# Start, codebook, snapshot and stage-boundary re-ordering in a one-core attention and feed-forward kernel

## What was changed

- `a2` has two buffers; `keep_a2(s)` waits for `block_12(s - 2)`, and comes ahead of `last_q(s - 1)` on ScalarE.
- `b12` and the differences `tt` have two buffers, used in turn by the four groups; ScalarE's copies of the differences (`x_differences`) are a function of their own, placed after a weight split.
- TensorE runs 6 matmuls on a tile of ones before the condition matrices arrive and 13 more while the mixing matrix is built; ScalarE makes one small copy before its first work.
- The first products wait for the parts of groups that they read, not for whole groups; in step 0 the order of p5 and p6 is exchanged.
- The codebook preparation is cut in three: `code_steps` ahead of the groups, `code_order` in step 1, `code_scales` in step 2. `lora` and `normalised` go from step 0 to steps 3 and 4, `first_level` to step 5; steps 1 to 4 do no level, and six steps (8, 17, 26, 35, 44, 53) do two instead of two steps (20, 40), the second later in the step.
- The stores of the value steps are issued in another order. The first values of the last stage have a third buffer (`vb_first`), their load is issued in the last value step, and `shift`, `invert`, `transpose_p(1)`, `split_o(0)` and `low_o` come up to a step earlier.

```diff
-    return 0 if s < 1 or s > 61 else 2 if s in (20, 40) else 1
+    return 0 if s < 5 or s > 61 else 2 if s in (8, 17, 26, 35, 44, 53) else 1
...
-        b12, tt = sqst[:, 0, :], {j: sqst[:, j, :] for j in (1, 2, 3, 4)}
+        b12 = (sqst[:, 0, :], snap[:, 2, :])
+        tt = ({j: sqst[:, j, :] for j in (1, 2, 3, 4)},
+              {j: qreg[:, 1536 + j * 512:2048 + j * 512] for j in (1, 2, 3, 4)})
...
-        a1, a2, a3 = (snap[:, i, :] for i in range(3))
+        a1, a3, a2 = snap[:, 0, :], snap[:, 2, :], (snap[:, 1, :], snap[:, 3, :])
...
+        vb_first = qreg[:, 3072:4096].rearrange("p (t n) -> p t n", t=TC)
...
                 if s == N_ST - 1:
                     sp.wait_ge(w_eff_done, 2)
                     load_wo(1)
+                    load_v(1)
...
-            for c in (11, 12, 21, 22):
-                sp.wait_ge(v_stored[c], 16 * N_V)
-            load_v(1)
...
             for b in range(STEPS):
                 c, p = b // NP, b % NP
+                if b == 1:
+                    for c in (11, 12, 21, 22):
+                        sp.wait_ge(v_stored[c], 16 * N_V)
...
+            def warm_up(count):
+                for _ in range(count):
+                    pe.matmul(bank[7][:, 0:P], rqk[:, 0:P], rqk[:, 0:P], start=True, stop=True)
+            pe.wait_ge(warm_ready, 1)
+            warm_up(6)
...
             ins.then_inc(mix_raw, 1)
+            warm_up(13)
...
             def p1(s):
                 if s < 2:
-                    pe.wait_ge(x_act, 8 * (s + 1))
-                    pe.wait_ge(x_dve, 14 * (s + 1))
+                    pe.wait_ge(x_act, 8 * s + 5)
+                    pe.wait_ge(x_dve, 14 * s + 9)
...
             for s in range(N_QK):
-                p6(s)
-                p5(s)
                 if s == 0:
+                    p5(s)
+                    p6(s)
                     mix(3)
                 else:
+                    p6(s)
+                    p5(s)
                     scores_lo(s - 1)
+                if s == 4:
+                    pe.wait_ge(kept_hi, 3)
+                    lora(1)
                 p7(s)
                 p1(s + 1)
                 p2(s + 1)
-                if s == 0:
+                if s == 3:
                     pe.wait_ge(ld_quant[0], 48)
+                    pe.wait_ge(kept_lo, 3)
                     lora(0)
-                    lora(1)
...
             def keep_a2(s):
                 act.wait_ge(p_done[6], s + 1)
-                if s >= 1:
-                    act.wait_ge(c12_done, s)
+                if s >= 2:
+                    act.wait_ge(c12_done, s - 1)
...
                 else:
+                    keep_a2(s)
                     last_q(s - 1)
-                    keep_a2(s)
...
-                if g >= 1:
-                    dve.wait_ge(t_lo, 4 * g)
+                if g >= 2:
+                    dve.wait_ge(t_lo, 4 * (g - 1))
...
             for s in range(N_QK):
                 h = s // 2
                 if s >= 1:
                     block_12(s - 1)
-                if s == 1:
+                if s == 5:
                     first_level(0)
-                for _ in range(levels_qk(s)):
+                if levels_qk(s):
                     level(0, taken)
                     taken += 1
...
+                if s == 4:
+                    normalised(1)
...
+                if s == 3:
+                    normalised(0)
                 if s >= 1:
                     keep_scores(s - 1, False)
+                if s == 1:
+                    code_order(NCODE // 2)
+                if s == 2:
+                    code_scales()
+                if levels_qk(s) == 2:
+                    level(0, taken)
+                    taken += 1
...
                 if s == 0:
                     low_qk(4, 1)
                     low_qk(1, 1)
-                    prepare_code()
-                    normalised(0)
-                    normalised(1)
...
                 if u == 30:
-                    invert(0)
                     transpose_p(0)
+                    low_o()
                 if u == 31:
-                    low_o()
+                    transpose_p(1)
```

More of the change, by code:

```diff
@@ L99, in build @@
         ident = sb("ident", [P, P])
-        ones = sb("ones", [P, P])
+        ones = sb("ones", [P, C])
         rqk = sb("rqk", [P, NT * C])
@@ L125, in build @@
         wraw = sb("wraw", [P, 2048])
-        snap = sb("snap", [P, 3, 512])
+        snap = sb("snap", [P, 4, 512])
         qreg = sb("qreg", [P, 4096])
@@ L164, in build @@
         qm = qreg[:, 3072:4096]
-        la = (accr[0:RANK, 1536:2048], accr[0:RANK, 3072:3584])
-        lbt = (accr[0:RANK, 3584:4096], accr[0:RANK, 3584:4096])
+        la = (qreg[0:RANK, 3072:3584], accr[0:RANK, 3072:3584])
+        lbt = (qreg[0:RANK, 3584:4096], accr[0:RANK, 3584:4096])
         s_v = qreg[:, 0:2048]
@@ L204, in bank_c, with values @@
             return bank[6 - 4 * (s % 2)]
+        def values(b):
+            return vb_first if b == 1 else vb[b % 2]
         def pv_bank(b, h):
@@ L230, in build @@
         iota_done = sem("iota_done")
+        warm_ready = sem("warm_ready")
         const_done = sem("const_done")
@@ L357, in _ @@
             sp.wait_ge(mixed, 4 * KI)
+            sp.wait_ge(t_lo, 16)
             sp.dma_start(qv[0], w2[:, 0:1024]).then_inc(ld_quant[0], 16)
@@ L418, in load_v @@
                 c, p = b // NP, b % NP
-                sp.dma_start(vb[b % 2], v_spill[p, c * TC:(c + 1) * TC].rearrange("t p n -> p t n"))\
+                sp.dma_start(values(b), v_spill[p, c * TC:(c + 1) * TC].rearrange("t p n -> p t n"))\
                   .then_inc(ld_v[b % 2], 16)
@@ L440, in _ @@
                     for c in (11, 12, 21, 22):
-                        sp.wait_ge(v_stored[c], 16 * 4)
+                        sp.wait_ge(v_stored[c], 16 * 8)
                     load_v(0)
@@ L446, in _ @@
                     load_wo(1)
-                store_v(s, 11, c11_done)
+                    load_v(1)
+                if s == N_QK:
+                    store_v(s, 11, c11_done)
+                store_v(s, 22, c22_done)
+                if s + 1 < N_ST:
+                    store_v(s + 1, 11, c11_done)
                 store_v(s, 21, c21_done)
-                store_v(s, 22, c22_done)
                 store_v(s, 12, c12_done)
@@ L571, in p2 @@
                 weights(s, 2)
+                if s < 2:
+                    pe.wait_ge(x_act, 8 * s + 8)
+                    pe.wait_ge(x_dve, 14 * s + 13)
                 if s >= 2:
@@ L578, in p6 @@
                 if s < 2:
-                    pe.wait_ge(t_lo, 8 * (s + 1))
+                    pe.wait_ge(t_lo, 8 * s + 7)
                 pe.wait_ge(a1_kept, s + 1)
@@ L584, in p5 @@
                 weights(s, 5)
+                if s < 2:
+                    pe.wait_ge(w_lo[6], 1)
+                    pe.wait_ge(t_lo, 8 * s + 5)
                 if s >= 2:
@@ L590, in p7 @@
                 weights(s, 7)
+                if s < 2:
+                    pe.wait_ge(t_lo, 8 * s + 6)
                 pe.wait_ge(a2_kept, s + 1)
@@ L595, in p4 @@
                 weights(s, 4)
+                if s < 2:
+                    pe.wait_ge(t_lo, 8 * s + 8)
                 pe.wait_ge(a3_kept, s + 1)
@@ L606, in scores_lo @@
                 pe.wait_ge(c21_done, s + 1)
-                if s == 0:
+                if s == 3:
                     pe.wait_ge(lora_used, 1)
-                else:
+                elif s >= 1:
                     pe.wait_ge(kept_lo, s)
@@ L677, in pv @@
                 for t in range(TC):
-                    ins = pe.matmul(pv_bank(b, h)[:, t * P:(t + 1) * P], vb[b % 2][:, t, h * DH:(h + 1) * DH],
+                    ins = pe.matmul(pv_bank(b, h)[:, t * P:(t + 1) * P], values(b)[:, t, h * DH:(h + 1) * DH],
                                     pt[:, b % 2, h, t, :], start=True, stop=True)
@@ L805, in _ @@
             act.dma_start(idx_i[:, :], cond_idx).then_inc(ld_cond, 16)
-            act.dma_start(vec[:, :, :], vecs).then_inc(ld_vec, 16)
             act.dma_start(cb[:, :], codebook).then_inc(ld_code, 16)
             act.dma_start(sl[:, :], scale_log).then_inc(ld_code, 16)
+            act.dma_start(vec[:, :, :], vecs).then_inc(ld_vec, 16)
+            act.wait_ge(const_done, 1)
+            act.activation(qn[:, 0:1], ones[:, 0:1], ACT.Copy)
             def split_qk(g, h):
@@ L862, in x_blocks @@
                 act.wait_ge(mixed, 4 * g + 2)
-                if g >= 1:
-                    act.wait_ge(x_dve, 7 * (g - 1) + 4)
-                act.activation(b12, mix_bank(g, 1)[:, :], ACT.Copy).then_inc(x_act, 1)
+                if g >= 2:
+                    act.wait_ge(x_dve, 7 * (g - 2) + 4)
+                act.activation(b12[g % 2], mix_bank(g, 1)[:, :], ACT.Copy).then_inc(x_act, 1)
                 act.wait_ge(mixed, 4 * g + 3)
@@ L869, in x_blocks, with x_differences @@
                 act.activation(xs_hi[:, 1, kt, cols], mix_bank(g, 3)[:, :], ACT.Copy).then_inc(x_act, 1)
```

(86 more changed lines are left out.)

11 lines of the change are left out of this document (2 added, 9 removed).

## What the kernel has to compute

```python
w  = weights[condition]                                   # x: (64, 32, 512)
h  = einsum('bct,bcd->bdt', x, w)                         # condition mixing
q, k, v = h @ Wq + bq, h @ Wk + bk, h @ Wv + bv           # 512 -> 32 heads x 128
q, k = rms_norm(q, gq), rms_norm(k, gk)
x = x + softmax(q k^T / sqrt(128)) v @ Wo + bo            # sequence of 32, batch 64
# second block: codebook-quantised weight with a LoRA term, then 8 low-rank experts
n     = (weight + lora_delta) / exp(scale_log)
idx   = searchsorted(thresholds, n)                       # 64 codes
w_eff = codebook[idx] * exp(scale_log) + lora_delta
y = x @ w_eff.T
x = x + experts(y)                                        # softmax router, rank 16
```

## Where the time went without the edit

| what | value |
|---|---|
| median of three runs | 1653.35 us (1653.0 to 1655.25) |
| profiled execution, own time | 1652.45 us |
| its span | 1650.6 us |
| TensorE matmuls busy | 1593.6 us (97%), 9360 matmuls |
| VectorE busy | 1193.5 us (72%) |
| ScalarE busy | 713.6 us (43%) |
| GpSimd busy | 734.7 us (45%) |
| share of the chain that ended last on TensorE | 86% |
| mean granted TensorE clock | 0.988 |

### Its profile

The page is one execution under the profiler, slowest core; times in us unless marked ns, Lnnn a source line. Parts: engine busy times, 40 slices in busy tenths (PEclk is TensorE's granted clock), DMA queues, the critical chain, the costliest instruction groups (busy, mean ns, idle before and its releaser), DMA issues.

```text
span 1650.6 us, 24851 instructions
## 1 busy us (share of the span) xinstructions
PE 1593.6 (97%) x9360; PEld 1406.0 (85%) x9360; DVE 1193.5 (72%) x1848; ACT 713.6 (43%) x1199; POOL 734.7 (45%) x530
## 2 busy tenths in 40 slices
PE   6699999999999999999999999997999999999998
PEld 6588888888888888887999999996888888888886
DVE  5678888888888888887388888885566566566553
ACT  5466666566665666665323333333332221221220
POOL 5256666666666666665334444442442111111100
PEclk9899999999999999999999999998999999999999
DMA  3011101111011110111334444354454333333321
GB/s 132 32 39 39 33 26 39 39 40 38 21 39 39 39 39 20 39 39 39 108 117 129 128 128 128 128 161 136 152 172 153 90 103 114 90 103 114 90 92 37
DMA packets 105863, 133.95 MB, mean 81 GB/s; under 512 B 6016, under 2 KB 88064, under 8 KB 105232
## 3 DMA queue, kind: packets, MB, share of 16 engines
q1 hardware_dynamic: 105280, 132.23, 24.8%
q10 hardware_dynamic: 464, 0.13, 0.0%
HBM read 86.20 MB, written 46.14 MB: 80 GB/s over the span
## 4 chain that ended last, share of the span: by engine, by line
PE 86%; DVE 7%; DMA 3%; issue 1%; ACT 1%; POOL 1%; SPq 0%; DVEq 0%; ACTq 0%
PE bank L536 35%; PE bank L723 21%; PE bank L545 13%; PE bank L678 7%; PE bank L624 3%; PE bank L612 3%; DMA v_spill<-vo 2%; DVE qreg L1316 1%; DVE accr L1317 1%; PE bank L778 1%; PE bank L761 1%; POOL xs_lo L1129 1%; DVE sqst L1377 1%; DVE qreg L1317 0%; PE bank L521 0%
## 5 line engine op out<-in xcount | busy, mean ns | idle before, releaser
L536 PE MATMUL bank<-xs_hi,wa 128*128 128x512 f32 x1792 | 587.9, 397 | 15.8 <-ACT snap L888 8.1
L1139 POOL TENSOR_TENSOR accr<-accr,sqst 128x512 f32<-128x512 f32 x248 | 362.6, 1467 | 229.2 <-ACT sqst L911 179.1
L536 PEld LDWEIGHTS bank<-xs_hi,wa 128*128 128x128 f32 x1792 | 338.7, 189 | 84.9 <-ACT snap L888 8.9
L536 PE MATMUL bank<-xs_lo,wa 128*128 128x512 f32 x896 | 350.9, 392 | 0.0
L545 PE MATMUL bank<-wv,xs_hi 128*128 128x256 f32 x1792 | 327.2, 285 | 6.4 <-ACT snap L890 4.1
L723 PE MATMUL bank<-ot,wo_main 128*128 128x512 f32 x1344 | 320.4, 394 | 0.0
L723 PEld LDWEIGHTS bank<-ot,wo_main 128*128 128x128 f32 x1344 | 249.0, 189 | 49.2
L545 PEld LDWEIGHTS bank<-wv,xs_hi 128*128 128x128 f32 x1792 | 281.7, 193 | 10.2 <-ACT snap L890 5.5
L545 PE MATMUL bank<-wv,xs_lo 128*128 128x256 f32 x896 | 254.7, 284 | 0.0
L1529 DVE SCALAR_TENSOR_TENSOR ot<-bank,vec,ot 128x512 fp32r<-128x512 f32 x128 | 95.4, 751 | 191.3 <-ACT ot L1034 183.4
L1339 DVE COPY sqst<-bank 32x128 f32<-32x128 f32 x512 | 147.0, 287 | 109.4 <-PE bank L624 98.5
(11 more groups left out here) (171 smaller groups left out, 1889.5 us busy)
## 6 DMA issues: line engine op xcount, KB each, us to landing
sqst<-v_spill SPq DMA_DIRECT2D x64, 512.0 KB, 3.9
wraw<-in_wqk SPq DMA_DIRECT2D x32, 512.0 KB, 3.5
v_spill<-vo SPq DMA_DIRECT2D x64, 256.0 KB, 2.5
v_spill<-sqst SPq DMA_DIRECT2D x64, 256.0 KB, 2.2
score_spill<-sqst SPq DMA_DIRECT2D x32, 256.0 KB, 2.0
wraw<-in_wv SPq DMA_DIRECT2D x16, 512.0 KB, 5.6
wraw<-score_spill SPq DMA_DIRECT2D x16, 512.0 KB, 5.4
accr<-in_wo SPq DMA_DIRECT2D x16, 512.0 KB, 4.7
```

Source lines behind the costliest of these rows:

```text
L536: ins = pe.matmul(dst[:, :], wa[:, col:col + P], xpart[:, j - 1, kt, n * CH:(n + 1) * CH], start=(first and k == 0), stop=(k == 5), skip_g ...
L1139: pool.tensor_tensor(a, a, sq_slot(count), ALU.add).then_inc(acc_done, 1)
```

## A guess before measuring

TensorE, busy for 97% of the span, bounds the kernel, so only its 57 us without a matmul and its half clock can be won: 1653.35 - 23 - 1.6 - 8.8 - 3 = 1617 us, 8 times in 10 between 1607 and 1629.

## On the chip

Change in run time: -2.3%.

The changed kernel takes 1616.55 us (median of four runs, 1615.28 to 1616.64), the kernel before 1653.43 us beside it. The ratio is 0.9773 (95% interval 0.9756 to 0.979), 37 us less. The profiled execution took 1615.28 us, with a span of 1613.7 us; the other three took 1616.50 to 1616.64 us.

The account below looks back on a forecast made before the run.

Parts of the forecast that it names:

- the start: First stretch of the kernel: with two buffers GpSimd's groups follow each other, 23 us won, and 1.6 more for half clock.
- The point from which TensorE runs without a gap: At the start: this point comes at 46 us, some friction included, instead of 69.05 us.
- the half clock behind it: Behind the start: the first 24 matmuls take 7.06 us where 5.46 is usual; 1.6 us won.
- the codebook work and `normalised` could take the place of four levels: Codebook preparation and `normalised` leave the start's path for the place of the four levels steps 1 to 4 no longer do.
- The second `a2` buffer: Takes most of the 4.1 us of short waits on that snapshot, say 3 us.
- Six double levels: Six instead of two may cost a little, about what `keep_a2` gives in the query steps; no term in the sum.
- The passage to the last stage: Loading the second pair of values in the last value step removes a wait and half clock: 8.8 us.
- 6.8 us wait for the second pair of values: At the passage to the last stage: TensorE's wait for values loaded only after all stores goes, 6.8 us.
- 2.0 us of half clock behind it: At the passage to the last stage: the 16 matmuls behind the wait take 3.78 us instead of 1.78; this goes.

Follow-up runs that it names:

- a kernel with the same start: The changed kernel with the stores of the value steps in the old order (11, 21, 22, 12 of one step): 1616.68 us, ratio 0.9779 to the kernel before.

## Looking back

### Why the prediction was right, and which of its steps were wrong

The forecast was 1617 us and the kernel took 1616.55 us, but the sum was right only because its misses cancelled.

**The main cause: the start, forecast 24.6 us, measured 25.6 us at the first upper scores and 22.8 us once TensorE has done the same work in both kernels.** The point from which TensorE runs without a gap was forecast at 46 us instead of 69.05; it came at 45.06, and the half clock behind it (24 matmuls in 7.06 us instead of 5.46) went too. The experiments split the 22.8 us. With codebook preparation, LoRA and `normalised` back in step 0, on top of single difference buffers (1628.18 us; the same kernel also has one edit at the passage to the last stage, told below), TensorE had lost another 10.4 us by the fourth upper scores: in VectorE's queue this work stood ahead of `block_12(0)`, and TensorE waited 7.6 us for it, as in the kernel before; 1.5 us were a wait for the LoRA weights, which the trace of before does not have. That is the largest part. Single difference buffers alone cost 7.0 us (the kernel took 1623.14 us), since GpSimd's groups start 7.5 to 9.1 us apart instead of 6. The 19 extra calls for TensorE are worth 0.1 us (1617.24 us without them). 1.35 us of the profiled run's gain is chance: the array was faster early on, and a kernel with the same start did not have that. Some 4 us are left for the finer waits and the order of the first products; these were not taken apart.

**A term left out: the LoRA products were moved, not removed.** The prediction counted the start's gain at a point which both LoRA products preceded in the kernel before and follow in the changed one. They take TensorE 1.12 us each there, and the two steps that hold them are 2.75 us longer than the same steps before, with TensorE without a matmul for 0.11 us. So the gain fell from 25.6 to 22.8 us by the fourth step; with LoRA back in step 0 the 2.75 us were not lost. That the codebook work and `normalised` could take the place of four levels at next to no cost, as the prediction had it, is borne out by the same 0.11 us.

**The second `a2` buffer: the wrong place.** The prediction put 3 us on it, for short waits that the trace of before shows in the value steps, and next to nothing in the query steps. The value steps gained 5.5 us, yet going back to one `a2` buffer lost only 0.4 us there, and going back to the old order of the stores 0.15 us until value step 26 (1616.68 us in all). What gained the 5.5 us stays open: either of the two may be enough by itself, but both undone together was not tried. In the query steps the buffer carries the rest of the change: with one buffer, and `keep_a2` behind `last_q` again, the kernel took 1633.61 us, 17 us more. TensorE stalled for the snapshot three times in the first steps (7.1 us lost) and in each of the six steps with two levels (12.6 us lost). The second buffer lets VectorE be late with one step without holding TensorE.

**Six double levels "may cost a little": they gained.** Each of the two double steps of before (20 and 40) stalled TensorE by 1.9 us, 3.7 us in all. Of the six of after, steps 17, 35 and 53 cost 0.2 us each and the others nothing, which the second `a2` buffer allows, as the run with one shows.

**The passage to the last stage: forecast 8.8 us, measured 5.3 us.** This is the step that failed most. The prediction had a 6.8 us wait for the second pair of values and 2.0 us of half clock behind it both go. The wait for the values did go. But nothing in the sum allowed for a second thing that held the second pair of heads. `transpose_p(1)` stood behind `block_12(95)`, which needs the very last product, so TensorE waited 2.52 us for it, and half clock followed: 16 matmuls took 2.58 us (3.78 before, 1.78 at full clock), the next 24 took 6.49 (6.28 before, 5.46 at full clock). So 4.3 us of the wait and 1.0 us of half clock were won. In the kernel with the codebook work put back, the transpose was also drawn ahead of that block: the stretch from the last value product to the second projection took 9.86 us instead of 13.39. The trace of before could have told this: there the transposes ran behind the same block, from 1136.68 to 1138.46 us, 3.5 us after the last value product, hidden behind the DMA wait that ended at 1141.72. The Trainium skill, "TensorE: Matmul & The Clock Gate", section "Architectural detail: the array is 16× 32×32, not 1× 128×128", says that VectorE takes its queue strictly in order; this trace agrees, the transposes start at 1103.63 us, after the block at 1103.02.

**Not foreseen.** The first pair of heads (`pv(0, 0)`) no longer waits 3.3 us but 0.4, and that step gains 2.9 us. In both traces its start follows the end of its own transposes (1128.43 us before, 1096.51 us after), which the change lets come earlier by drawing `shift` and `invert` forward; no run tests this alone. Against it, the passage from queries to values lost 2.4 us to half clock (a granted clock of 0.81 instead of 0.90 between the upper scores of steps 61 and 62). Most of this cannot be put down to the change: 1.5 us of it lie in a stretch (from the last upper scores to value step 0) that took 16.1 us in the changed kernel's trace and 14.5 to 14.6 us in all seven others, and the whole passage took 37.1 us in the kernel before and between 35.9 and 39.5 us in kernels with the change.

In sum: 25.6 (start) - 2.75 (LoRA products) + 3.7 - 0.7 (double levels) - 2.4 (queries to values) + 5.5 (value steps) + 2.9 (first pair of heads) + 5.3 (passage to the last stage) - 0.3 (after it) is 36.9, against 36.4 forecast. What was won beyond the forecast in the value steps, at the double levels and for the first pair made up what the start and the passage lacked.

### What to carry to other kernels

Before you count a wait as gained, look for what stands next behind it on each engine; the waiter may need a second thing that the long wait hid. Work off the critical path should stand in an engine's queue behind what the bottleneck needs, and a second buffer for a small snapshot can be worth more by letting that engine run late than by the waits that the trace shows on it. Check a right total against a ledger of the same points in both traces, and take care that the bottleneck has done the same work in both by each point: work that was only moved looks like a gain until then.

### What the runs showed of the hardware that was not expected

The granted clock reads 1.00 from the first microsecond in all eight traces, yet the same 16 matmuls (16x64, first issued near 3.9 us) took 2.13 us in one trace and 3.64 to 3.67 us in the seven others. So at the start the page's clock does not tell the level. The Trainium skill, "TensorE: Matmul & The Clock Gate", section "What's actually happening", says that the throttled state is the default and that activity releases it; the rates here agree (26 matmuls of the same form in 5.6 us where the array was still slow, in 3.2 us where it was fast).

A fixed number of extra matmuls in TensorE's queue costs more while the array is slow (5.6 instead of 3.2 us for these 26): they delayed mixing from 10.91 to 12.91 us and gave back as much, since the first 24 mixing matmuls then took 2.69 us instead of 4.93.

Where half clock falls at the passage from queries to values differs between kernels with the same matmuls there. From the upper scores of step 61 to value step 0 it took 35.9 us in the kernel without the extra matmuls at the start (granted clock 1.00 between the upper scores of steps 61 and 62) and 39.5 us in the changed kernel (0.81 there), a spread of 3.6 us. What decides it was not settled.
